# GpSimd scales the attention probabilities and ScalarE puts the causal masks into the score banks, in a one-core adaLN layer

## The chip, the cores and the metric

One core of a Trainium2 chip runs the whole kernel. The time is the device time of one execution in microseconds; the time before is the median of three runs, 708.91 us (708.11 to 711.63).

## The reference

Sixteen batches of 256 tokens with 128 features pass through one layer: adaptive layer norm and a one-head causal attention with a gated residual, then a second adaptive norm and a block "ffn" that itself holds an attention and a mixture of experts. The change is in that inner attention, with 16 query heads, 4 key and value heads, and 64 features per head:

```python
q = q * cos + _neg_half(q) * sin            # k too
qg = q.reshape(b, t, G, HKV, K)
scores = jnp.einsum('btghk,bThk->bghtT', qg, k)
mask = jnp.tril(jnp.ones((t, t), bool))
scores = jnp.where(mask, scores, -jnp.inf) / np.float32(np.sqrt(K))
p = jax.nn.softmax(scores, axis=-1)
out = jnp.einsum('bghtT,bThv->btghv', p, v).reshape(b, t, HQ * V)
return out @ wo
```

Behind it come an RMS norm, a router that picks two of eight experts per token with a capacity, the experts' three products with a gelu, and the sum of all.

## The kernel before

**Stages.** A setup (weights, modulation rows, tables), then sixteen batches in a software pipeline, then an expert stage over 39 blocks of 128 sorted rows. The batch stage is five instruction streams, one per engine, each in an order written out by hand in a string: `PE_ORDER` (line 86), `DVE_ORDER`, `ACT_ORDER`, `POOL_ORDER` and `SP_ORDER`. `work` (line 114) runs such a string once per body. A letter gives the stage of an item (a: first attention, f: projections, q: inner attention, t: output projection and routing, s: scatter of rows), and `LAG` with the marks `<` and `>` says for which batch it stands, so an item with `<<` belongs to an older batch. Semaphores join the engines.

**Inner attention.** A batch has three units (`UNITS`, line 77): units 0 and 1 are the second 128 query tokens with two of four query groups each, against 256 keys; unit 2 is the first 128 query tokens with all four groups against 128 keys. A unit has four score banks in PSUM, one per key head, 128x512 each; there is one set of four. Its items are

- `q_S` (TensorE, line 588): wait until the older unit's exponentials have left the banks (line 593), write the causal mask by a matmul of `ident_bf` with `mask_bf` (line 596), and add the scores (line 602);
- `q_m` (VectorE, line 1112): the negated maxima of a bank;
- `q_e` (ScalarE, line 805): exponentials into `probs`, with their sums, one instruction per group;
- `q_r` (VectorE, line 1120): the reciprocals of the sums;
- `q_x` (GpSimd, line 958): spread eight reciprocals over 64 columns each in `widened`;
- `q_R` (TensorE, line 627) and `q_b` (ScalarE, line 827): transpose that into a ring bank and copy it to `spread`;
- `q_T` (TensorE, line 616) and `q_c` (ScalarE, line 819): transpose the probabilities and copy them to `probsT`;
- `q_V` (TensorE, line 635): the product with the values;
- `q_o` (VectorE, line 1129): multiply that by `spread` into `attnT`.

There are four spreads in a batch, one for each of units 0 and 1 and two for unit 2. Every product but the scores lands in a ring of four PSUM banks, taken in TensorE's order (`ring_uses`, line 128). `probs`, `probsT`, `psum_of` and `rden` have two buffers, used by alternate units.

**Around it.** TensorE projects q, k and v (line 573), VectorE multiplies q and k by the rotary tables (lines 1203 and 1204), and GpSimd adds the parts (line 956). GpSimd also forms reciprocal roots (lines 937 and 939), the base rows of the output (`t_base`, from line 974) and issues the scatter of rows (line 992). The output projection is line 699. VectorE's routing is a string of small instructions (lines 1223 to 1286), each of which waits for the one before (`link`).

```python
masked = scores[kv][:, :].rearrange("p (g t) -> p g t", t=nk)[:, :, i * P:nk]
mm(masked, ident_bf[:, :], mask_bf[:, :].unsqueeze(1).to_broadcast([P, 512 // nk, P]),
   start=True, stop=False, skip_group_check=True)
```

## Time and profile before

| | |
|---|---|
| median of three runs | 708.91 us |
| the profiled execution, its own time | 710.07 us |
| its span, first to last instruction | 708.3 us |
| mean granted TensorE clock | 0.954 |
| TensorE busy, weight loads busy | 90%, 73% of the span |
| VectorE, ScalarE, GpSimd busy | 75%, 67%, 46% |

The profile is of one execution. Busy time is that of compute instructions, overlapping ones counted once. TensorE's matmuls overlap, so a run of them is shorter than their number times the mean of one. "PE" is TensorE's matmuls, "PEld" its weight loads, "DVE" VectorE, "ACT" ScalarE, "POOL" GpSimd. A group of instructions is named by its line, what it writes and what it reads.

### The profile page before, as it was taken

What the parts mean: (1) busy time and instruction counts of PE and PEld (TensorE: products, weight loads), DVE (VectorE), ACT (ScalarE), POOL (GpSimd) and SP (SyncE); (2) the same over time, 40 slices, a digit from 0 to 9 for tenths busy, and PEclk for the clock granted to TensorE, in tenths of its full rate; (3) what the DMA queues carried; (4) which work ended last, traced back from release to release, by engine and by line L of the source; (5) the groups of instructions that cost most, each with busy time, mean ns of one, the idle gap of its engine ahead of it and who ended that gap; (6) DMA issues with size and microseconds to landing.
All of it is one profiled execution on the core that took longest, in us unless ns stands there. A gap on an engine that the chain in (4) does not pass through costs nothing.

```text
span 708.3 us, 18774 instructions
## 1 busy us (share of the span) xinstructions
PE 636.7 (90%) x6009; PEld 515.1 (73%) x6009; DVE 532.9 (75%) x1661; ACT 473.3 (67%) x1760; POOL 328.1 (46%) x492
## 2 busy tenths in 40 slices
PE   4648899999999999999999999999999988619993
PEld 2536678787878787878787878787777866409993
DVE  4437776888888888888888888888887664466883
ACT  1325887777778786969687878787787766105552
POOL 1124352536463646464646455545364534322675
PEclk9769999999999999999999999999999999858997
DMA  6887300010101010101010101000010100027730
...
DMA packets 36544, 44.18 MB, mean 62 GB/s; under 512 B 4390, under 2 KB 30194, under 8 KB 36448
## 3 DMA queue, kind: packets, MB, share of 16 engines
q1 hardware_dynamic: 33152, 35.74, 16.4%
...
q8 instruction: 50, 0.82, 0.5%
q14 instruction: 46, 0.38, 0.2%
...
## 4 chain that ended last, share of the span: by engine, by line
PE 79%; DVE 5%; DMA 4%; issue 3%; POOL 3%; SPq 3%; ACT 3%; POOLq 0%; DVEq 0%; ACTq 0%
PE scores L602 13%; PE ring L625 12%; PE ring L648 11%; PE ring L573 10%; PE ring L699 8%; PE scores L755 4%; PE scores L596 4%; PE ring L633 4%; PE ring L763 2%; DMA x_in<-in_L_attn_x 2%; ACT probs L815 2%; PE ring L689 1%; PE ring L658 1%; POOL qT L956 1%; PE ring L670 1%
## 5 line engine op out<-in xcount | busy, mean ns | idle before, releaser
L815 ACT ACTIVATE probs<-scores,negmax 128x128 f32<-128x128 f32 (+1 forms) x512 | 209.1, 452 | 1.2 <-DVE negmax L1117 1.2
L1117 DVE TENSOR_REDUCE negmax<-scores 128x2 f32<-128x512 f32 (+1 forms) x192 | 121.7, 683 | 36.9 <-PE scores L602 35.7
L825 ACT COPY probsT<-ring 128x512 f32<-128x512 f32 x192 | 103.2, 591 | 61.2 <-PE ring L625 61.1
L956 POOL TENSOR_TENSOR qT<-turned 128x256 f32<-128x256 f32 x128 | 91.9, 739 | 79.1 <-DVE turned L1204 79.1
L815 ACT ACTIVATION_READ_ACCUMULATOR probs<-scores,negmax 128x1 f32 x512 | 121.7, 238 | 0.0
L625 PE MATMUL ring<-ident,probs 128*128 128x128 f32 x768 | 102.8, 276 | 4.7 <-ACT probs L815 3.5
L625 PEld LDWEIGHTS ring<-ident,probs 128*128 128x128 f32 x768 | 86.6, 142 | 22.3 <-issue 16.4
L602 PE MATMUL scores<-kT,qT 32*128 32x128 f32 (+1 forms) x2048 | 100.2, 338 | 0.0
L648 PE MATMUL ring<-probsT,vtok 128*64 128x256 f32 (+1 forms) x640 | 93.3, 429 | 0.0
L602 PEld LDWEIGHTS scores<-kT,qT 32*128 32x128 f32 x2048 | 81.1, 188 | 16.0 <-issue 13.5
L573 PE MATMUL ring<-xrT,wqkv_sb 128*128 128x256 f32 x320 | 85.9, 395 | 1.4 <-ACT probsA L851 1.4
L965 POOL COPY widened<-rden 128x512 f32<-128x512 f32 x64 | 39.2, 613 | 93.6 <-PE ring L633 52.1
L648 PEld LDWEIGHTS ring<-probsT,vtok 128*64 128x64 f32 x640 | 41.7, 136 | 35.8 <-issue 17.9
L1203 DVE TENSOR_TENSOR turned<-ring,rope 128x512 f32<-128x512 f32 x80 | 54.9, 686 | 13.9 <-PE ring L573 13.7
L573 PEld LDWEIGHTS ring<-xrT,wqkv_sb 128*128 128x128 f32 x320 | 56.5, 196 | 9.0 <-issue 2.3
L699 PE MATMUL ring<-wo_sb,attnT 128*128 128x128 f32 x512 | 61.4, 279 | 0.0
L699 PEld LDWEIGHTS ring<-wo_sb,attnT 128*128 128x128 f32 x512 | 60.1, 196 | 0.5 <-issue 0.4
L1204 DVE TENSOR_TENSOR turned<-ring,rope 128x512 f32<-128x512 f32 x80 | 54.3, 678 | 0.0
L1003 POOL DMA_INDIRECT out_dram<-qT,result_row x39 | 39.2, 1005 | 32.6 <-DVE result_row L1316 18.1
L755 PE MATMUL scores<-qT,probs 128*128 128x128 f32 x312 | 43.8, 286 | 0.0
L832 ACT COPY spread<-ring 128x512 f32<-128x512 f32 x64 | 38.0, 597 | 7.8 <-PE ring L633 7.8
L755 PEld LDWEIGHTS scores<-qT,probs 128*128 128x128 f32 x312 | 40.5, 203 | 0.0
...
## 6 DMA issues: line engine op xcount, KB each, us to landing
...
```

The source lines that it names most:

```text
L573: last = mm(bank[:, m * T:(m + 1) * T], wqkv_sb[:, columns + m * P:columns + (m + 1) * P], xrT[:, :], start=True, stop=True)
L602: last = mm(scores[kv][:, m * nk:(m + 1) * nk], qT[k][rows, g, a, i * P:(i + 1) * P], kT[k][rows, a, 0:nk], start=False, stop=a == 1, skip ...
L625: last = tr(bank[:, at:at + P], probs[p][:, kv, first:first + P], ident[:, :])
L648: last = mm(bank[K * m:K * m + K, at:at + width], vtok[k][:, kt, kv, :], probsT[p][:, kv, kt * width:(kt + 1) * width], start=kt == 0, sto ...
L699: last = mm(bank[:, i * D:(i + 1) * D], attnT[k][:, ch, i * P:(i + 1) * P], wo_sb[:, ch, :], start=ch == 0, stop=ch == NCH - 1)
L755: last = mm(scores[j % DEEP][:, m * P:(m + 1) * P], we[j % WBUFS][:, m * P:(m + 1) * P], xbT[j % 2], start=True, stop=True)
L815: last = nc.scalar.activation(probs[p][:, kv, m * nk:(m + 1) * nk], scores[kv][:, m * nk:(m + 1) * nk], ACT.Exp, bias=negmax[p][:, kv, m:m ...
L825: emptied(nc.scalar.copy(probsT[unit(u, n)[1]][:, kv, :], bank_of(f"q_T{u}{kv}", n)[:, :]), f"q_T{u}{kv}", n)
L956: last = nc.gpsimd.tensor_tensor(dst[:, a, :], by_cos[:, a, :], by_sin[:, 1 - a, :], ALU.add)
L1117: v.tensor_reduce(negmax[p][:, kv, 0:len(groups)], scores[kv][:, :].rearrange("p (g t) -> p g t", g=len(groups)), AX_X, ALU.max, negate=Tr ...
L1203: tt(by_cos[:, :, :], both, rope[:, 0:1, :].to_broadcast([P, 2, T]), ALU.mult)
L1204: emptied(tt(by_sin[:, :, :], both, rope[:, 1:3, :], ALU.mult), item, n)
```

## The change

- `q_x`, `q_R` and `q_b` go, with `widened` and `spread`. A new item `q_n` on GpSimd, one for each unit and key head, multiplies each group's part of `probs` in place by its reciprocal: two instructions of 128x256 for units 0 and 1, four of 128x128 for unit 2. The transposes `q_T` wait for `q_n`; `q_o` is a plain copy.
- The mask matmuls of `q_S` go. A new item `q_k` on ScalarE, one for each unit and key head, waits for that bank's older exponentials and copies a whole mask table (128x512, bf16; in `masks[1]` zeros stand where all keys are allowed) into the bank. The scores are added to what stands there. Once, at the start, four matmuls write a mask table into the four banks.
- VectorE makes the two mask tables in the setup.
- All four order strings are new; `SP_ORDER` and `LAG` are the same.

```diff
--- before.py
+++ after.py
@@ -75,8 +75,6 @@
 
 
 UNITS = [(1, (0, 1)), (1, (2, 3)), (0, (0, 1, 2, 3))]
-
-SPREADS = ["0", "1", "20", "21"]
 PROJECTED = ("f_k", "f_q0", "f_q1", "f_q2", "f_q3")
 
 
@@ -84,23 +82,24 @@
 
 
...
 POOL_ORDER = """
-    a_rms<< t_rms<< f_q3<< q_x21<< f_q2<< q_x20<< a_rstd> q_x0< a_rstd2< f_k< f_q0< s_send<< t_base<< q_x1<
-    f_q1<
+    q_n00<< q_n03<< f_q0<< a_rms<< t_base<<< f_q1<< q_n12<< q_n13<< q_n10<< a_rstd2< q_n11<< q_n21<< q_n22<<
+    q_n20<< t_rms<< f_q2<< q_n23<< a_rstd> f_q3<< s_send<< q_n01< q_n02< f_k<
 """
 
 SP_ORDER = """
@@ -152,7 +151,7 @@
 
 
 MAXIMA, EXPS, RECIPROCALS = places_in(DVE_ORDER, "q_m"), places_in(ACT_ORDER, "q_e"), places_in(DVE_ORDER, "q_r")
-WIDENED = places_in(POOL_ORDER, "q_x")
+NORMED, MASKS = places_in(POOL_ORDER, "q_n"), places_in(ACT_ORDER, "q_k")
 
 
 def span(start, size):
...
+        masks = [sb(f"masks{i}", [P, 512], BF16) for i in range(2)]
...
-        rden = [sb(f"rden{k}", [P, 16]) for k in range(2)]
-        widened = [sb(f"widened{k}", [P, 512]) for k in range(2)]
+        rden = [sb(f"rden{k}", [P, HKV, 4]) for k in range(2)]
         probsT = [sb(f"probsT{k}", [P, HKV, 512]) for k in range(2)]
         stage_f32 = probsT[1][:, 0, 0:2 * P].rearrange("p (m t) -> p m t", m=2)
-        spread = [sb(f"spread{k}", [P, 512]) for k in range(2)]
 
         attnT = [sb(f"attnT{k}", [P, NCH, T]) for k in range(2)]
         loaded = attnT[1][:, :, :].rearrange("p c t -> p (c t)")
@@ -357,7 +355,10 @@
         s_negmax = sem("negmax_ready")
         s_exps = sem("exponentials_ready")
         s_rden = sem("rden_ready")
...
         s_var = sem("var_ready")
         s_rstd = sem("rstd_ready")
         s_xn = sem("xn_ready")
@@ -562,6 +563,11 @@
             pe.wait_ge(s_setup_dve, SETUP_ALL)
             pe.wait_ge(s_wa, LOADED_A)
 
+            pe.wait_ge(s_maskdone, 1)
+            for kv in range(HKV):
+                last = mm(scores[kv][:, :], ident_bf[:, :], masks[1][:, :], start=True, stop=True)
+            last.then_inc(s_scorebanks, 1)
+
             def take(item, n):
 
                 wait(pe, s_free[USE[item, n] % RING], USE[item, n] // RING)
@@ -590,11 +596,7 @@
                     i, groups = UNITS[u]
                     nk = (i + 1) * P
                     pe.wait_ge(s_roped, 5 * n + (3 if u == 0 else 5))
-                    wait(pe, s_exps, all_exps(*before(u, n)))
-                    for kv in range(HKV):
-                        masked = scores[kv][:, :].rearrange("p (g t) -> p g t", t=nk)[:, :, i * P:nk]
-                        mm(masked, ident_bf[:, :], mask_bf[:, :].unsqueeze(1).to_broadcast([P, 512 // nk, P]),
-                           start=True, stop=False, skip_group_check=True)
+                    pe.wait_ge(s_masked, max(MASKS[f"q_k{u}{kv}", n] for kv in range(HKV)))
                     for m, g in enumerate(groups):
                         for a in range(2):
                             for kv in range(HKV):
@@ -617,21 +619,13 @@
                     u, kv = int(item[3]), int(item[4])
                     i, groups = UNITS[u]
                     number, p = unit(u, n)
-                    pe.wait_ge(s_exps, EXPS[f"q_e{u}{kv}", n])
+                    pe.wait_ge(s_normed, NORMED[f"q_n{u}{kv}", n])
                     at = 0
                     for kt in range(i + 1):
                         for m in range(len(groups)):
                             first = m * (i + 1) * P + kt * P
                             last = tr(bank[:, at:at + P], probs[p][:, kv, first:first + P], ident[:, :])
                             at += P
-                elif item[0:3] == "q_R":
-                    u = int(item[3])
-                    i, groups = UNITS[u]
-                    number, p = unit(u, n)
-                    pe.wait_ge(s_wide, WIDENED["q_x" + item[3:], n])
-                    for m in range(4):
-                        last = tr(bank[:, m * P:(m + 1) * P], widened[SPREADS.index(item[3:]) % 2][:, m * P:(m + 1) * P],
-                                  ident[:, :])
                 elif item[0:3] == "q_V":
                     u = int(item[3])
                     i, groups = UNITS[u]
@@ -816,6 +810,15 @@
                             probs[p][:, kv, m * nk:(m + 1) * nk], scores[kv][:, m * nk:(m + 1) * nk], ACT.Exp,
                             bias=negmax[p][:, kv, m:m + 1], accum_out=psum_of[p][:, kv, m:m + 1])
                     last.then_inc(s_exps, 1)
+                elif item[0:3] == "q_k":
+
+                    u, kv = int(item[3]), int(item[4])
+                    older, m = before(u, n)
+                    if m >= 0:
+                        act.wait_ge(s_exps, EXPS[f"q_e{older}{kv}", m])
+                    else:
+                        act.wait_ge(s_scorebanks, 1)
+                    nc.scalar.copy(scores[kv][:, :], masks[UNITS[u][0]][:, :]).then_inc(s_masked, 1)
                 elif item[0:3] == "q_c":
                     u, kv = int(item[3]), int(item[4])
                     older, m = before_last(u, n)
@@ -824,12 +827,6 @@
                     made(act, f"q_T{u}{kv}", n)
                     emptied(nc.scalar.copy(probsT[unit(u, n)[1]][:, kv, :], bank_of(f"q_T{u}{kv}", n)[:, :]),
                             f"q_T{u}{kv}", n)
-                elif item[0:3] == "q_b":
-                    part = "q_R" + item[3:]
-                    m = SPREADS.index(item[3:])
-                    taken(act, "q_V" + SPREADS[m - 2], n if m >= 2 else n - 1)
-                    made(act, part, n)
-                    emptied(nc.scalar.copy(spread[m % 2][:, :], bank_of(part, n)[:, :]), part, n)
                 elif item == "a_xnT":
                     made(act, "a_qk", n - 1)
                     made(act, "a_va", n - 1)
@@ -955,16 +952,16 @@
                     for a in range(2):
                         last = nc.gpsimd.tensor_tensor(dst[:, a, :], by_cos[:, a, :], by_sin[:, 1 - a, :], ALU.add)
                     last.then_inc(s_roped, 1)
-                elif item[0:3] == "q_x":
-
-                    u = int(item[3])
-                    m = SPREADS.index(item[3:])
-                    made(pool, "q_R" + SPREADS[m - 2], n if m >= 2 else n - 1)
+                elif item[0:3] == "q_n":
+                    u, kv = int(item[3]), int(item[4])
+                    i, groups = UNITS[u]
+                    p = unit(u, n)[1]
+                    nk = (i + 1) * P
                     pool.wait_ge(s_rden, RECIPROCALS[f"q_r{u}", n])
-                    first = 8 * int(item[4:] or 0)
-                    nc.gpsimd.tensor_copy(widened[m % 2][:, :].rearrange("p (c d) -> p c d", d=K),
-                                          rden[unit(u, n)[1]][:, first:first + 8].unsqueeze(2).to_broadcast([P, 8, K])
-                                          ).then_inc(s_wide, 1)
+                    for m in range(len(groups)):
+                        part = probs[p][:, kv, m * nk:(m + 1) * nk]
+                        last = nc.gpsimd.tensor_scalar(part, part, rden[p][:, kv, m:m + 1], None, ALU.mult)
+                    last.then_inc(s_normed, 1)
                 elif item == "t_rms":
                     rsqrt(n, rms3[:, :], ms3_eps[:, :], ms3[:, :], 1.0 / D, 1e-6, s_ms3, s_ms3eps, s_rms3)
                 elif item == "t_base":
@@ -1020,6 +1017,7 @@
 
 
             v.memset(ones_bf[:, :], 1.0)
+            v.memset(masks[1][:, :], 0.0)
             v.memset(seen_bf[:, :, :], 0.0)
             v.memset(filled_bf[:, :], 0.0)
             for k in range(2):
@@ -1060,9 +1058,13 @@
             link(ts(modT[:, 1, :], ring[0][:, NBATCH:2 * NBATCH], 1.0, None, ALU.add), s_setup_dve)
             assert count[id(s_setup_dve)] == SETUP_ALL
             dve.wait_ge(s_const, 4 * 16)
+            v.tensor_copy(ident_bf[:, :], ident[:, :])
             v.tensor_copy(mask_bf[:, :], stage_f32[:, 0, :])
+            v.tensor_copy(masks[0][:, :].rearrange("p (m t) -> p m t", t=P),
+                          stage_f32[:, 0:1, :].to_broadcast([P, 4, P]))
+            v.tensor_copy(masks[1][:, :].rearrange("p (m i t) -> p m i t", i=2, t=P)[:, :, 1, :],
+                          stage_f32[:, 0:1, :].to_broadcast([P, 2, P])).then_inc(s_maskdone, 1)
             v.tensor_copy(upper_bf[:, :], stage_f32[:, 1, :])
-            v.tensor_copy(ident_bf[:, :], ident[:, :])
             dve.wait_ge(s_wa, LOADED_A)
 
             def norm(dst, src, mv_, rstd_):
@@ -1121,28 +1123,24 @@
                     u = int(item[3])
                     number, p = unit(u, n)
                     older, m = before_last(u, n)
-                    wait(dve, s_wide, max(WIDENED[f"q_x{older}{half}", m] for half in halves(older)) if m >= 0 else 0)
+                    wait(dve, s_normed, max(NORMED[f"q_n{older}{kv}", m] for kv in range(HKV)) if m >= 0 else 0)
                     dve.wait_ge(s_exps, all_exps(u, n))
                     groups = len(UNITS[u][1])
-                    v.reciprocal(rden[p][:, 0:HKV * groups].rearrange("p (h g v) -> p h v g", h=2, v=2),
-                                 psum_of[p][:, :, 0:groups].rearrange("p (h v) g -> p h v g", h=2)).then_inc(s_rden, 1)
+                    v.reciprocal(rden[p][:, :, 0:groups], psum_of[p][:, :, 0:groups]).then_inc(s_rden, 1)
                 elif item[0:3] == "q_o":
                     u, half = int(item[3]), item[4:]
                     i, groups = UNITS[u]
                     part = f"q_V{u}{half}"
-                    over = spread[SPREADS.index(item[3:]) % 2][:, :]
                     made(dve, "t_wo0", n - 2)
-                    taken(dve, f"q_R{u}{half}", n)
                     made(dve, part, n)
                     to = attnT[k][:, :, i * P:(i + 1) * P].rearrange("p (g v) t -> p v g t", v=2)
                     if i:
                         shape = dict(v=2, g=len(groups))
-                        emptied(tt(to[:, :, groups[0]:groups[-1] + 1, :],
-                                   bank_of(part, n)[:, :].rearrange("p (v g t) -> p v g t", **shape),
-                                   over.rearrange("p (v g t) -> p v g t", **shape), ALU.mult), part, n)
+                        emptied(v.tensor_copy(to[:, :, groups[0]:groups[-1] + 1, :],
+                                              bank_of(part, n)[:, :].rearrange("p (v g t) -> p v g t", **shape)), part, n)
                     else:
-                        emptied(tt(to[:, int(half), :, :], bank_of(part, n)[:, :].rearrange("p (g t) -> p g t", t=P),
-                                   over.rearrange("p (g t) -> p g t", t=P), ALU.mult), part, n)
+                        emptied(v.tensor_copy(to[:, int(half), :, :],
+                                              bank_of(part, n)[:, :].rearrange("p (g t) -> p g t", t=P)), part, n)
                 elif item == "a_st":
                     if n > 0:
                         row_statistics(n)
```

## Rows read from the trace of the kernel before

**Rows 1.** The page: busy time of each engine; TensorE by slices.

```profile
PE 636.7 (90%) x6009; PEld 515.1 (73%) x6009; DVE 532.9 (75%) x1661; ACT 473.3 (67%) x1760; POOL 328.1 (46%) x492
...
PE   4648899999999999999999999999999988619993
```

**Rows 2.** Busy time by stretch (us, instructions in brackets), then clock, DMA share, GB/s.

```profile
100.00:120.00 20.00, 20.00 (x192) 15.90 (x191) 15.57 (x32) 16.51 (x68) 6.78 (x11) 1.00 0.05 17
214.84:318.55 103.71, 103.71 (x1031) 83.05 (x1030) 87.84 (x274) 81.37 (x308) 53.98 (x85) 1.00 0.11 31
```

**Rows 3.** Chain of waits, 140 to 300 us, line 699, first and last of five.

```profile
150.06 3.57 PE ring L699 x32
...
288.21 3.57 PE ring L699 x32
```

**Rows 4.** Waits of 140 to 520 us: total us, times, longest us.

```profile
ACT probsT L825 <- PE ring L625: 32.0, 44, 3.1
...
DVE negmax L1117 <- PE scores L602: 15.9, 22, 1.5
...
PE scores L596 <- POOL qT L956: 1.0, 1, 1.0
```

**Rows 5.** Chain of waits, 140 to 300 us, shares by line.

```profile
by line: PE scores L602 17.1%; PE ring L625 16.1%; PE ring L648 16.0%; PE ring L573 12.3%; PE ring L699 11.2%; PE scores L596 5.2%; PE ring L633 5.1%; PE ring L658 2.7%; PE ring L689 2.7%; PE ring L670 1.9%; PE ring L663 1.6%; PE ring L675 
```

**Rows 6.** Groups by shape, ScalarE's and VectorE's 512-column instructions: busy us, mean ns.

```profile
L825 ACT COPY probsT<-ring 128x512 f32<-128x512 f32 x192 | 103.2, 591 | 61.2 <-PE ring L625 61.1
...
L1140 DVE TENSOR_TENSOR attnT<-ring,spread 128x512 f32<-128x512 f32 x32 | 22.1, 690 | 18.2 <-PE ring L648 18.2
...
L1302 DVE COPY probs<-w_sb 128x512 f32 x39 | 16.7, 432 | 3.5 <-issue 3.5
...
271.88 1.56 ACT L825 COPY probsT<-ring 128x512 f32<-128x512 f32 x3 [1.18 <-PE ring L625]
```

**Rows 7.** Groups by shape, GpSimd: busy us, mean ns of one.

```profile
L965 POOL COPY widened<-rden 128x512 f32<-128x512 f32 x64 | 39.2, 613 | 93.6 <-PE ring L633 52.1 <-DVE rden L1127 41.6
...
L992 POOL DMA_INDIRECT expert_rows<-xf,scatter_idx x32 | 33.5, 1047 | 8.3 <-issue 7.5 <-POOL xf L984 0.9
...
L939 POOL TENSOR_TENSOR rstd<-var_eps,small 128x2 f32<-128x2 f32 x32 | 22.4, 700 | 2.7
...
L978 POOL TENSOR_TENSOR base_tmp<-base_tmp,h 128x256 f32<-128x256 f32 x16 | 11.7, 729 | 1.3
...
L937 POOL TENSOR_SCALAR var_eps<-mv 128x2 f32<-128x2 f32 x32 | 6.2, 193 | 30.2 <-DVE mv L1037 27.7
```

**Rows 8.** VectorE beside GpSimd: lines (ns min/median/max), timeline, groups of 140 to 520 us.

```profile
L1164 DVE TENSOR_SCALAR biasA<-biasA x16: 168/510/731, 19.2 to 475.5; 128x2 f32<-128x2 f32 x16
...
L1263 DVE TENSOR_TENSOR mine_bf<-mine,has x16: 174/175/176, 143.0 to 622.8; 128x16 bf16<-128x16 f32 x16
...
268.34 0.60 POOL L965 COPY widened<-rden 128x512 f32<-128x512 f32 x1
...
268.46 0.51 DVE L1164 TENSOR_SCALAR biasA<-biasA 128x2 f32<-128x2 f32 x1
...
L1191 DVE SCALAR_TENSOR_TENSOR h<-xn,rstd,mod_in 128x128 f32<-128x128 f32 x22 | 15.8, 758 | 0.4
...
L1187 DVE SCALAR_TENSOR_TENSOR xn<-base_all,mv,mod_in 128x128 f32<-128x128 f32 x22 | 10.7, 525 | 0.0
L1217 DVE SCALAR_TENSOR_TENSOR xf<-h,rms,g_bc 128x128 f32<-128x128 f32 x22 | 6.7, 348 | 0.6
...
L1070 DVE TENSOR_SCALAR xn<-x_in,mv,rstd 128x128 f32<-128x128 f32 x20 | 6.6, 370 | 0.0
```

**Rows 9.** Timeline of the start (start us, us), and the wide mask matmul's group.

```profile
11.42 0.23 DVE L1063 CAST mask_bf<-probsT 128x128 bf16<-128x128 f32 x1
...
11.84 0.60 DVE L1070 TENSOR_SCALAR xn<-x_in,mv,rstd 128x128 f32<-128x128 f32 x2
...
L596 PE MATMUL scores<-mask_bf,ident_bf 128*128 128x512 bf16 x64 | 16.4, 379 | 0.0
```

24 lines of the change are left out of this document (14 added, 10 removed).

## The prediction

> **What bounds the kernel now.** I read the page first. TensorE is busy 90% of the span, VectorE 75%, ScalarE 67%, GpSimd 46%, and the slices of 17.7 us show TensorE at 9 or more from the sixth to the thirty-second, so to about 560 us [rows 1]. The table of stretches sharpens it: from 100 us TensorE is busy all of the time at the full clock, and in a stretch of exactly three batches for 103.71 of 103.71 us [rows 2]. The output projection of line 699 comes back in the chain of waits every 34.5 us (138.15 us over four batches) [rows 3]: that is the period of one batch. Full rate lasts from about 100 to about 560 us, 460 us or 13.3 periods. The waits of 140 to 520 us, eleven batches, confirm it: TensorE waited for another engine 1.0 us in all, while ScalarE waited 32.0 us for transposed probabilities and VectorE 15.9 us for scores [rows 4]. So a microsecond taken from TensorE in a batch is worth one, until another engine's own work is as long. Per batch (the three-batch row over three) the demands are TensorE 34.57, VectorE 29.3, ScalarE 27.1 and GpSimd 18.0 us [rows 2].
>
> **TensorE's side.** Two things go. On the chain of waits of 140 to 300 us, all of it TensorE's, the mask matmuls ahead of the scores (line 596) have 5.2% and the transposes of the spreads (line 633) 5.1% [rows 5]. These 160 us are 4.63 periods, so the masks cost 1.80 us a batch and the spreads 1.76. Together 3.55 us: TensorE needs 31.0 us a batch. The transposes of the probabilities, the value products and the projections stay as they are.
>
> **ScalarE's side.** Four copies of spreads go: a 128x512 copy has a mean of 0.59 us, and three in a row take 1.56 [rows 6], so I count 0.55 each, 2.2 us a batch. Twelve copies of a mask into a score bank come, 128x512 from bf16 in SBUF to PSUM. No row has that pair. Bounds from the copies out of PSUM: 0.49 us, the step from one to the next in that run ((1.56 - 0.59)/2), and 0.59 us; a tenth more for writing a bank makes 0.65 the high end. I take 0.55, as the width is what the copies share: 6.6 us. ScalarE comes to 27.1 - 2.2 + 6.6 = 31.5 us (30.8 to 32.7). It is no longer an engine with slack. The mask copy also stands behind the exponentials in ScalarE's queue, and the scores of the next unit on TensorE wait for the last of four; what queues behind that wait is all of TensorE. Before, the matmul mask stood there, about as long, so the loop from exponentials to next scores keeps its length; what changes is that ScalarE must now be on time for it.
>
> **GpSimd's side.** The four widenings go (0.61 us each, 2.4 us). Thirty-two scalings come in each batch: sixteen of 128x256 and sixteen of 128x128, in place, with a column of reciprocals. No row has such a shape. Low end: the copy of 512 columns is 0.613 us and the scaling of two columns 0.193 us [rows 7], so a column costs (0.613 - 0.193)/510 = 0.82 ns, and 256 columns 0.40, 128 columns 0.30 us. High end: a tensor_tensor of 256 columns, 0.73 us, and half-way from there to the two columns 0.46 us for 128. I take the low end, since copy and scaling have one input stream each: 16 x 0.70 = 11.2 us (high end 19.0). GpSimd comes to 18.0 - 2.4 + 11.2 = 26.8 us (34.6 at the high end, which alone would be the old period). What queues behind the scalings on GpSimd is the rotation sums for q and k, the gates and the row scatters.
>
> **VectorE's side.** The last step (lines 1140 and 1144) becomes a copy. Its input stays in PSUM, and the product takes 0.69 us; the only cheaper row of this width, 0.43 us, is a copy within SBUF [rows 6]. I take no change (bounds 0 and -1.0 us a batch). The reciprocals keep their count. What does change is the neighbour. A scaling of two columns on line 1164 takes 0.168 us at its fastest and 0.510 in the median; at 268.46 us it takes 0.51 and ends just as GpSimd's copy of 268.34 ends. Line 1191 has the shape of line 1217, which is at 0.348 us, and a mean of 0.758 in the full-rate stretch [rows 8]. So such instructions of VectorE stand still while a GpSimd instruction on SBUF runs. The Trainium skill (SBUF — State Buffer, Who interferes with whom) says the same in general: GpSimd shares a pair of SBUF ports with VectorE as an exclusive lock, held for a whole instruction. By that rule the scalings are not free for VectorE, and the trace agrees.
>
> Twenty-two small instructions of a batch have SBUF operands only (routing, ranks, scores) and hardly meet GpSimd today: they stand at 0.15 to 0.19 us, like line 1263, which is 174 to 176 ns in all sixteen batches [rows 8]. GpSimd's time on SBUF operands will be 26.8 less the two row scatters (2.1 us in all) and the four reciprocal roots (0.19 and 0.70 us each, 3.6 us) [rows 7], so 21 of 33 us, 0.65. A random arrival waits for half of a 0.35 us instruction: 22 x 0.65 x 0.17 = 2.4 us. The six wide ones that are not at 0.758 yet (lines 1070, 1187 and 1217, two each at 0.370, 0.525 and 0.348) have 2.1 us to lose in all; a third of it is 0.7. VectorE comes to 29.3 + 3.1 = 32.4 us, the largest demand of the four. If all met a scaling (0.34 us each, and the wide ones all at 0.758), it would be 29.3 + 7.5 + 2.1 = 38.9.
>
> **Start and end.** TensorE now waits for the mask tables before its first transpose, and seeds the four score banks. VectorE's casts for the tables stand ahead of the first normalisation at 11.84 us, which TensorE waits for; a cast of 128 columns is 0.23 us, the two wide ones maybe 0.6 together. A mask matmul of 512 columns is 0.38 us, four 1.5 [rows 9]. About 2 us late, or 0 if the idle shares of the first slices (4, 6, 4 tenths busy) take it up. At the end the last unit's chain has four scalings in it that were beside it: 1.5 us. Together +3.5 (0 to 4). The expert stage (from 640 us) doesn't change, nor do any DMAs.
>
> **The sum.** Period: VectorE's 32.4 us, plus 0.8 us, half of the 1.4 us a batch that it waits for scores today (15.9 us over eleven [rows 4]), because four engines at 27 to 32 us of 33 no longer have room to be early for each other. That gives 33.2 us. Change: 13.3 x (33.2 - 34.55) + 3.5 = -14.5 us. The profiled execution took 710.07 us for a span of 708.3, so it would take 695.5; the median is 1.2 below that execution, so I forecast 694.
>
> **Rivals**, by the same sum (708.9 + 3.5 + 13.3 x (period - 34.55)):
>
> *The lock on VectorE decides (0.20).* It sits in the routing blocks: each small instruction is linked to the next (line 1015), so after the first wait they fall in step with GpSimd and each waits for a whole scaling. With two thirds of the 9.6 us, VectorE has 35.7 us of work: 728 us. It passes the old period once more than about 5.2 of those 9.6 us come true, with no other waits. For it: lines 1164 and 1191 stand at the waiting value already. Against it: the order of work may keep them apart, as it does for the routing now.
>
> *GpSimd's price (0.13).* Scalings at the tensor_tensor price give GpSimd 34.6 us plus its waits, a period near 35.3: 722 us. For it: the arithmetic rows on GpSimd are at 0.73 us for 256 columns [rows 7]. Against it: the copy of 512 in 0.61.
>
> The Trainium skill (GPSIMD Engine Reference, Performance versus the Vector engine) puts a tight one-input loop at 769 ns for 512 elements; by that figure a scaling of 256 would be an estimated 0.57 us and GpSimd near 31 us, but the copy row, 0.613 us for 512, is faster than that.
>
> *The locks hardly meet (0.12).* ScalarE and TensorE set the period at 31.5 us: 672 us. For it: TensorE has no waits today, so the order can be kept that tightly. Against it: ScalarE had 7.4 us a batch to spare when that was so.
>
> *All gain given back (0.10).* Period 34.1 to 34.5 through missed hand-overs at the scores: 706 to 712 us, 709 in the middle, no change that can be told.
>
> **How the numbers follow.** My case (0.45) spans periods of 32.4 to 34.0 us, 684 to 705 us. A measurement of this kernel tells about 0.5%, 3.5 us, from no change. Faster: 0.45 + 0.12 = 0.57; same 0.10; slower 0.33. The range 670 to 724 us takes in the clean case and GpSimd's price and cuts the far ends of the lock and of a gain without any stall.
>
> **What would show it.** Right: line 699 comes back every 33.2 us; TensorE's busy share of the full-rate stretch falls below 1 for the first time, with waits for masks or for scaled probabilities; scalings at 0.40 and 0.30 us; mask copies at 0.55; lines like 1263 up from 0.175 towards 0.35; ScalarE near 31.5 us a batch. Wrong: small VectorE instructions unchanged and a period near 31.5; or scalings above 0.6 us; or VectorE busy in all of the stretch with a period above 34.6.

## The result, and the profile after

The kernel became slower: 833.62 us (832.67 to 834.0), beside 710.27 us (708.11 to 711.98) for the kernel before, a ratio of 1.174 (1.170 to 1.178). Some executions of a kernel run in a slower state at a lower clock; a time below is the median of all runs with their lowest and highest, and a ratio compares fast runs alone. The forecast was 694.0 us, with a range of 670 to 724.

The page of the changed kernel, busy time and four of the rows of its 40 slices:

```profile
PE 625.9 (75%) x5565; PEld 507.6 (61%) x5565; DVE 548.7 (66%) x1664; ACT 538.5 (65%) x1888; POOL 671.0 (81%) x940
...
PE   4587798969696869696969696869596958644994
...
DVE  4475576868586858595949595858583835255884
...
POOL 1158899898989999999898989898989898631675
PEclk9887899989798979897989898989999989776998
```

GpSimd went from 328.1 to 671.0 us of work [rows 1]. It alone is at 8 or 9 tenths from the fourth slice to the thirty-fourth, while TensorE, which stood at 9 for twenty-seven slices [rows 1], now swings between 6 and 9. The granted clock falls below 1 where it does (0.887 over the span, 0.954 before). That comes with the waits: without the scalings (e3_narrow, below) the clock from 200 to 500 us is 1.00, here it is 0.90. But it also lengthens the work: the projections' matmul of line 579 has a mean of 473 ns, where 395 stood before.

The page's chain of work that ended last, by engine and by line, and the groups by shape (busy us, mean ns of one):

```profile
POOL 48%; PE 20%; DVE 17%; issue 9%; ACT 3%; DMA 1%; SPq 1%; POOLq 0%; DVEq 0%; ACTq 0%
POOL probs L963 32%; POOL qT L953 4%; PE scores L749 4%; PE ring L579 4%; DVE negmax L1119 2%; PE scores L604 2%; PE ring L627 2%; DVE attnT L1142 2%; PE ring L757 2%; POOL expert_rows L989 1%; POOL rstd L936 1%; POOL base_tmp L975 1%; POOL base_tmp L978 1%; POOL xf L981 1%; POOL rms L936 1%
```

```profile
L963 POOL TENSOR_SCALAR probs<-probs,rden 128x256 f32<-128x256 f32 x256 | 234.2, 934 | 8.9 <-DVE rden L1129 8.6
L963 POOL TENSOR_SCALAR probs<-probs,rden 128x128 f32<-128x128 f32 x256 | 150.1, 610 | 0.0
...
L821 ACT CAST scores<-masks 128x512 f32<-128x512 bf16 x192 | 111.6, 651 | 0.0
```

The scalings (line 963) take 0.934 and 0.610 us, where the forecast had 0.40 and 0.30; "scalings above 0.6 us" was one of its signs of being wrong. That is 384.3 us, 24.0 in a batch.

The timeline of GpSimd through one period (start us, us), with all the scalings in it; the reciprocal roots, two sums, the base rows and the row scatters are left out:

```profile
259.99 1.45 POOL L953 TENSOR_TENSOR qT<-turned 128x256 f32<-128x256 f32 x2
261.42 2.38 POOL L963 TENSOR_SCALAR probs<-probs,rden 128x128 f32<-128x128 f32 x4
...
268.82 3.66 POOL L963 TENSOR_SCALAR probs<-probs,rden 128x256 f32<-128x256 f32 x4
272.46 1.40 POOL L953 TENSOR_TENSOR kT<-turned 128x256 f32<-128x256 f32 x2
273.85 3.87 POOL L963 TENSOR_SCALAR probs<-probs,rden 128x256 f32<-128x256 f32 x4
277.70 1.40 POOL L953 TENSOR_TENSOR qT<-turned 128x256 f32<-128x256 f32 x2
...
281.72 0.61 POOL L971 TENSOR_TENSOR base_tmp<-xf,drop_score 128x256 f32<-128x256 f32 x1 [1.53 <-DVE drop_score L1272]
...
286.10 5.43 POOL L963 TENSOR_SCALAR probs<-probs,rden 128x256 f32<-128x256 f32 x6
...
292.60 8.79 POOL L963 TENSOR_SCALAR probs<-probs,rden 128x256 f32<-128x256 f32 x14
...
302.43 1.45 POOL L953 TENSOR_TENSOR qT<-turned 128x256 f32<-128x256 f32 x2
```

The pattern repeats after 302.43 - 259.99 = 42.4 us. The scalings in it are 2.38 + 3.66 + 3.87 + 5.43 + 8.79 = 24.1 us, and GpSimd waited once for another engine, 1.53 us. An engine whose queue is that full sets the period, and whoever needs it waits behind the scalings. The timeline of TensorE gives the same period by the output projection (line 693), seven batches apart, (499.59 - 200.13)/7 = 42.8 us (34.5 before [rows 3]), and the table of stretches shows GpSimd as the fullest engine:

```profile
200.13 3.73 PE L693 MATMUL ring<-wo_sb,attnT 128*128 128x128 f32 x32
...
499.59 3.73 PE L693 MATMUL ring<-wo_sb,attnT 128*128 128x128 f32 x32
```

```profile
200.00:500.00 300.00, 237.95 (x2211) 191.64 (x2210) 218.41 (x639) 218.21 (x775) 276.20 (x394) 0.90 0.08 25
```

The waits (total us, times, longest us) are not where one would look first:

```profile
PE ring L700 <- DVE xf L1215: 101.8, 16, 7.1
...
DVE xf L1215 <- POOL rms L936: 87.3, 16, 9.2
...
PE ring L627 <- POOL probs L963: 29.4, 26, 2.2
```

Only 29.4 us are waits of TensorE's transposes for scaled probabilities. The larger part, 101.8 us, is the wait for `xf` ahead of the routing. VectorE makes `xf` from the reciprocal root of line 936, and that small instruction (0.72 us) stands in GpSimd's queue between blocks of scalings. So three engines stand behind one queue, and the change looks, in the waits alone, like a fault of the routing. Whether another place for that root in GpSimd's queue would win anything was not tried; the queue itself is busy 276 of 300 us.

### The profile page after: what moved, and what is told of

Same layout as the page of the kernel before. It is cut to its first block, busy times and chain, and to the rows that moved or that the text cites. A ratio compares the mean times of both kernels' runs of the same rounds, so it can differ in the third digit from the quotient of the medians.

```text
span 832.2 us, 18270 instructions
## 1 busy us (share of the span) xinstructions
PE 625.9 (75%) x5565; PEld 507.6 (61%) x5565; DVE 548.7 (66%) x1664; ACT 538.5 (65%) x1888; POOL 671.0 (81%) x940
## 4 chain that ended last, share of the span: by engine, by line
POOL 48%; PE 20%; DVE 17%; issue 9%; ACT 3%; DMA 1%; SPq 1%; POOLq 0%; DVEq 0%; ACTq 0%
POOL probs L963 32%; POOL qT L953 4%; PE scores L749 4%; PE ring L579 4%; DVE negmax L1119 2%; PE scores L604 2%; PE ring L627 2%; DVE attnT L1142 2%; PE ring L757 2%; POOL expert_rows L989 1%; POOL rstd L936 1%; POOL base_tmp L975 1%; POOL base_tmp L978 1%; POOL xf L981 1%; POOL rms L936 1%
## 5 line engine op out<-in xcount | busy, mean ns | idle before, releaser
L963 POOL TENSOR_SCALAR probs<-probs,rden 128x128 f32<-128x128 f32 (+1 forms) x512 | 383.9, 772 | 8.9 <-DVE rden L1129 8.6
L828 ACT COPY probsT<-ring 128x512 f32<-128x512 f32 x192 | 110.2, 608 | 72.3 <-PE ring L627 71.3
L627 PE MATMUL ring<-ident,probs 128*128 128x128 f32 x768 | 120.7, 293 | 37.0 <-POOL probs L963 29.4
L627 PEld LDWEIGHTS ring<-ident,probs 128*128 128x128 f32 x768 | 94.3, 151 | 71.7 <-issue 57.7
L821 ACT CAST scores<-masks 128x512 f32<-128x512 bf16 x192 | 111.6, 651 | 0.0
L579 PE MATMUL ring<-xrT,wqkv_sb 128*128 128x256 f32 x320 | 108.1, 473 | 0.8 <-ACT xrT L882 0.7
L700 PE MATMUL ring<-ident,xf 128*128 128x128 f32 x32 | 10.3, 424 | 101.8 <-DVE xf L1215 101.8
L1215 DVE SCALAR_TENSOR_TENSOR xf<-h,rms,g_bc 128x128 f32<-128x128 f32 x32 | 22.7, 749 | 87.3 <-POOL rms L936 87.3
L579 PEld LDWEIGHTS ring<-xrT,wqkv_sb 128*128 128x128 f32 x320 | 70.6, 239 | 11.6 <-issue 2.4
L1201 DVE TENSOR_TENSOR turned<-ring,rope 128x512 f32<-128x512 f32 x80 | 54.7, 684 | 33.8 <-PE ring L579 23.6
```

Source lines behind the costliest of these rows:

```text
L579: last = mm(bank[:, m * T:(m + 1) * T], wqkv_sb[:, columns + m * P:columns + (m + 1) * P], xrT[:, :], start=True, stop=True)
L627: last = tr(bank[:, at:at + P], probs[p][:, kv, first:first + P], ident[:, :])
L821: nc.scalar.copy(scores[kv][:, :], masks[UNITS[u][0]][:, :]).then_inc(s_masked, 1)
L828: emptied(nc.scalar.copy(probsT[unit(u, n)[1]][:, kv, :], bank_of(f"q_T{u}{kv}", n)[:, :]), f"q_T{u}{kv}", n)
L963: last = nc.gpsimd.tensor_scalar(part, part, rden[p][:, kv, m:m + 1], None, ALU.mult)
L1201: tt(by_cos[:, :, :], both, rope[:, 0:1, :].to_broadcast([P, 2, T]), ALU.mult)
```

## The experiments

Table 1. The time, the period (rows of the output projection, five to nine batches apart) and busy time in the stretch of 200 to 500 us, each from that kernel's own profile. "Scalings" names what GpSimd does with the probabilities.

| kernel | scalings | masks | time, us | period | TensorE | VectorE | ScalarE | GpSimd |
|---|---|---|---|---|---|---|---|---|
| before | none | TensorE | 710 | 34.5 | 300 | 255 | 235 | 156 |
| after | 32, by column | ScalarE | 833.6 | 42.8 | 238 | 218 | 218 | 276 |
| e5_scale_only | 32, by column | TensorE | 836.9 | 42.7 | 247 | 217 | 176 | 278 |
| e2_constant | 32, by 1.0 | ScalarE | 803.5 | 41.2 | 243 | 225 | 224 | 268 |
| e3_narrow | 12 of 2 columns | ScalarE | 687.4 | 32.7 | 287 | 264 | 282 | 161 |
| e11_narrow_te_masks | 12 of 2 columns | TensorE | 682.7 | 33.5 | 294 | 257 | 223 | 159 |
| e1_tt_bank | 12 products | ScalarE | 740.0 | 36.8 | 267 | 273 | 253 | 226 |
| e5b_tt_scale_only | 12 products | TensorE | 724.4 | 35.9 | 277 | 281 | 210 | 227 |
| e10_tt_group | 32 products | TensorE | 779.2 | 41.1 | 256 | 262 | 181 | 225 |
| e4b_masks_only | none | ScalarE | 773.4 | 37.6 | 271 | 231 | 271 | 144 |
| e6_apart | 32, not in place | ScalarE | 1009.8 | 53.8 | 200 | 163 | 173 | 218 |
| e8_diagonal | diagonal squares | TensorE | 865.7 | 45.1 | 271 | 196 | 170 | 160 |

### Are the scalings the cause, and what of them

**e3_narrow** leaves the scalings nearly out. It and e11 leave out the division by the sums.

```diff
-                    for m in range(len(groups)):
-                        part = probs[p][:, kv, m * nk:(m + 1) * nk]
-                        last = nc.gpsimd.tensor_scalar(part, part, rden[p][:, kv, m:m + 1], None, ALU.mult)
-                    last.then_inc(s_normed, 1)
+                    part = probs[p][:, kv, 0:2]
+                    nc.gpsimd.tensor_scalar(part, part, 1.0, None, ALU.mult).then_inc(s_normed, 1)
```

> One scaling of 2 columns by a constant for each bank, 12 small instructions a batch in place of 32 wide ones (it leaves the division by the sums out). Everything else of the change stays. Theory 'price': GpSimd has about 18 us a batch, the period falls to what ScalarE, TensorE and VectorE need, 31.5 to 33 us, the time to 670 to 695. Rival 'order': the new order of work itself is slow, the time stays over 710.

Measured 687.38 us (683.51 to 693.88), ratio 0.971 (0.964 to 0.978). Everything else of the change is in this kernel, its order strings too, and it is faster than before. So the new order strings are not what made it slow, and the scalings' time on GpSimd accounts for all of the loss and more: 833.6 - 687.4 = 146 us. ScalarE, at 282 of 300 us, is now nearly as full as TensorE.

**e2_constant** scales by 1.0 in place of the column of reciprocals; it leaves out the division by the sums too.

```diff
-                        last = nc.gpsimd.tensor_scalar(part, part, rden[p][:, kv, m:m + 1], None, ALU.mult)
+                        last = nc.gpsimd.tensor_scalar(part, part, 1.0, None, ALU.mult)
```

> The 32 scalings multiply by the constant 1.0 in place of the column of reciprocals, all waits kept (it leaves the division by the sums out of the inner attention). If reading the column is what makes them slow, they fall to the copy's slope, 0.40 and 0.30 us, and the time to about 700 us. If the scaling in this form is slow in itself, they stay at 0.93 and 0.61 us and the time at 834. In between, the slope and the constant of a duration tell the two parts.

Measured 803.5 us in one run, with 0.859 and 0.534 us an instruction. The slope between the two widths is (859 - 534)/128 = 2.54 ns a column, and with the reciprocals it is (934 - 610)/128 = 2.53. The column operand adds some 0.076 us an instruction; the price for each column is the same with and without it.

**e6_apart** writes the scaled probabilities to `probsT`, so that nothing is done in place. That needs one more wait, for the value product that last read that buffer.

```diff
+                    for w_ in halves(older):
+                        made(pool, f"q_V{older}{w_}", b)
...
-                        last = nc.gpsimd.tensor_scalar(part, part, rden[p][:, kv, m:m + 1], None, ALU.mult)
+                        last = nc.gpsimd.tensor_scalar(to, part, rden[p][:, kv, m:m + 1], None, ALU.mult)
```

> The 32 scalings write into the buffer of the transposed probabilities in place of their own input, with one more wait, for the value product that last read that buffer. If working in place is what makes a scaling dear, 256 and 128 columns fall from 0.93 and 0.61 us towards 0.40 and 0.30; if not, they stay, and so does the time, 830 to 850 us.

Measured 1009.8 us in one run. Its group, the 256-column form:

```profile
L967 POOL TENSOR_SCALAR probsT<-probs,rden 128x256 f32<-128x256 f32 x256 | 232.6, 923 | 109.8 <-PE ring L642 105.8 <-DVE rden L1133 3.9
```

The instruction costs the same (923 ns), with VectorE busy only 54% of the stretch (163 of 300 us). So neither the place nor a busier VectorE makes the price. The time was expected at 830 to 850 us: the extra wait was mis-sized. GpSimd stood 105.8 + 66.1 = 171.9 us for the value products, a full queue with a wait in it.

**e7_prices** runs thirty GpSimd instructions one after another in the setup of the kernel before, three widths of five operations, twice.

```diff
+                for w in (128, 256, 512):
+                    nc.gpsimd.tensor_scalar(b[:, 0:w], a[:, 0:w], r[:, 0:1], None, ALU.mult).then_inc(s_probe, 1)
+                    steps.append(0); pool.wait_ge(s_probe, 2 + len(steps))
```

> Prices alone: the kernel before, with thirty GpSimd instructions in its setup, one after the other, while VectorE has little to do. Widths 128, 256 and 512, two rounds, of: scaling by a column, scaling by a constant, copy, product with a spread column, product of two tensors. If the 2.5 ns a column of the scalings (0.93 and 0.61 us for 256 and 128) is GpSimd's own, 512 columns by a column take 1.55 to 1.6 us here, and by a constant 1.5; the copy takes 0.61, the spread product 1.05, the product 1.28. If VectorE's contention made them slow in the changed kernel, scalings are at 0.3, 0.4 and 0.6 here.

The lines of that stretch, each with min/median/max ns, which here are 128, 256 and 512 columns: scaling by a column, scaling by 1.0, copy, product with one reciprocal spread over each half, product of two whole tiles.

```profile
L941 POOL TENSOR_SCALAR widened<-widened,rden x3: 615/924/1564, 8.1 to 9.8; 128x128 f32<-128x128 f32 x1, 128x256 f32<-128x256 f32 x1, 128x512 f32<-128x512 f32 x1
L944 POOL TENSOR_SCALAR widened<-widened x3: 574/851/1491, 11.5 to 13.1; 128x128 f32<-128x128 f32 x1, 128x256 f32<-128x256 f32 x1, 128x512 f32<-128x512 f32 x1
L947 POOL COPY widened<-widened x3: 288/403/617, 14.6 to 15.4; 128x128 f32<-128x128 f32 x1, 128x256 f32<-128x256 f32 x1, 128x512 f32<-128x512 f32 x1
L950 POOL TENSOR_TENSOR widened<-widened,rden x3: 400/613/1040, 16.2 to 17.3; 128x128 f32<-128x128 f32 x1, 128x256 f32<-128x256 f32 x1, 128x512 f32<-128x512 f32 x1
L956 POOL TENSOR_TENSOR widened<-widened,zeros x3: 454/724/1262, 18.4 to 19.8; 128x128 f32<-128x128 f32 x1, 128x256 f32<-128x256 f32 x1, 128x512 f32<-128x512 f32 x1
```

In quiet, the 256-column scaling is 924 ns, as in the full pipeline (934). A column costs 0.84 ns in a copy ((617 - 403)/256), 1.67 in a spread product, 2.10 in a product of two tiles and 2.50 in a scaling. The scaling, with one input stream, costs more than either product.

### Is there a cheaper form, and what does it do to VectorE

**e1_tt_bank** uses the spread product: one instruction for a whole bank.

```diff
-                    for m in range(len(groups)):
...
+                    bank = probs[p][:, kv, :].rearrange("p (g t) -> p g t", t=nk)
+                    by = rden[p][:, kv, 0:len(groups)].unsqueeze(2).to_broadcast([P, len(groups), nk])
+                    nc.gpsimd.tensor_tensor(bank, bank, by, ALU.mult).then_inc(s_normed, 1)
```

> The same scaling as one tensor_tensor per bank, with the reciprocals spread by the access pattern (stride 0): 12 instructions of 512 columns a batch in place of 32. Theory 'price' (GpSimd's own duration of the scalings sets the period): the nearest row, line 974 of before, has 0.61 us for 256 columns with such a spread operand, so about 1.05 us for 512, 12.6 us a batch in place of 24; GpSimd falls from 39.6 to about 28 us, the period from 42.4 to 33 to 35, the time to 700 to 730 us. Rival 'lock' (the durations are stretched by VectorE's hold on SBUF): longer instructions hold VectorE longer, the sum stays, 800 us or more. Rival 'order' (the hand-overs of the new order cost the time): 790 us or more.

Measured 739.96 us (736.0 to 745.07), ratio 1.041 (1.033 to 1.049). The product has a mean of 1.058 us, 12.7 us a batch in place of 24.0, and GpSimd falls to 226 of 300 us. The time lies above the 700 to 730 us that the price alone was expected to give. VectorE is now the fullest engine, and its work in the span rose from 548.7 to 597.0 us. The line of its second normalisation, min/median/max ns, and a stretch of the two engines' timelines:

```profile
L1184 DVE SCALAR_TENSOR_TENSOR xn<-base_all,mv,mod_in x32: 258/1075/1173, 29.9 to 524.7; 128x128 f32<-128x128 f32 x32
```

```profile
270.81 3.13 POOL L963 TENSOR_TENSOR probs<-probs,rden 128x512 f32<-128x512 f32 x3 [0.55 <-DVE rden L1128]
...
270.92 2.12 DVE L1184 SCALAR_TENSOR_TENSOR xn<-base_all,mv,mod_in 128x128 f32<-128x128 f32 x2
```

Two instructions that take 0.26 us each at their fastest take 2.12 us together beside three products of GpSimd. In the changed kernel the same instruction (line 1185) has a median of 345 ns.

**e5_scale_only** and **e5b_tt_scale_only** put the masks back on TensorE, the first with the scalings, the second with the products of e1.

```diff
-                    pe.wait_ge(s_masked, max(MASKS[f"q_k{u}{kv}", n] for kv in range(HKV)))
+                    wait(pe, s_exps, all_exps(*before(u, n)))
+                    for kv in range(HKV):
+                        masked = scores[kv][:, :].rearrange("p (g t) -> p g t", t=nk)[:, :, i * P:nk]
+                        mm(masked, ident_bf[:, :], mask_bf[:, :].unsqueeze(1).to_broadcast([P, 512 // nk, P]),
+                           start=True, stop=False, skip_group_check=True)
```

> The changed kernel with the masks written by TensorE again; the 32 scalings stay on GpSimd. Theory 'price': GpSimd sets the period with 39.6 us of work whatever else moves, so the time stays at 834 us within 1.5%. Rival 'the mask copies and their hand-overs cost part of it': 770 to 800 us.

> As e1_tt_bank, with the masks written by TensorE again. In e1_tt_bank VectorE is busy 91% of the full-rate stretch and its two-input instructions wait for the 1.06 us scalings. If that is what holds the period at 37.6 us, the masks do not matter: 740 us within 1.5%. If ScalarE's copies held it, the time falls to 710 to 720.

e5 took 836.88 us in one run, with GpSimd at 278 of 300: with that queue full, who writes the masks changes nothing. e5b took 724.36 us (723.49 to 726.14), ratio 1.019 (1.014 to 1.023), with VectorE at 281 of 300. It is the fastest form found that keeps the division on GpSimd, 16 us below e1 and still 1.9% above the kernel before. It lies between what the two theories had (740, and 710 to 720): VectorE has as much work in it as in e1 (595.4 and 597.0 us of the span), so that work is not all that holds e1, and ScalarE's mask copies cost there too.

**e10_tt_group** is e5b with one product for each group, so that what VectorE waits for is half or a quarter as long.

```diff
+                    for m in range(len(groups)):
+                        part = probs[p][:, kv, m * nk:(m + 1) * nk]
+                        last = nc.gpsimd.tensor_tensor(part, part, rden[p][:, kv, m:m + 1].to_broadcast([P, nk]), ALU.mult)
```

> e5b_tt_scale_only with one spread product for each group of queries in place of one for each bank: 32 instructions of 0.61 and about 0.39 us, 16 us of GpSimd a batch in place of 12.7, but each wait of VectorE ends sooner. If the length of what VectorE waits for decides, VectorE's 34.0 us a batch fall by 1 to 2 us and the time to 705 to 717. If the number of GpSimd's microseconds decides, VectorE waits longer in sum: 730 to 745 us.

Measured 779.19 us (777.34 to 781.02), ratio 1.096 (1.092 to 1.099), outside both expectations. The products cost 621 and 409 ns, 246.7 us in all against 198.9, and VectorE's work is 600.7 us for 595.4 in e5b. A row of each engine's timeline shows why shorter products spared VectorE nothing:

```profile
250.68 2.31 POOL L961 TENSOR_TENSOR probs<-probs,rden 128x256 f32<-128x256 f32 x4
...
250.14 2.95 DVE L1228 TENSOR_TENSOR picked<-small,idxf 128x32 f32<-128x32 f32 x1
```

A routing instruction of VectorE, 0.19 us at its fastest in the changed kernel (line 1235), stands through four products that follow one another without a gap. It has a mean of 2949 ns from 200 to 500 us, and 675 in e5b. No engine is full in this kernel (VectorE 262, TensorE 256 of 300 us): what grew is the time of VectorE's routing, a chain of small instructions each of which waits for the one before. That this is the whole of the 55 us above e5b was not shown.

**e9_locks** measures by itself the hold, a VectorE instruction's standing still beside a GpSimd instruction, in the setup of the kernel before: GpSimd runs eight scalings, then eight spread products, then eight copies, each of 512 columns, and VectorE beside each a chain of four instructions, repeated six times.

```diff
+                    link(tt(spread[1][:, 0:2], spread[0][:, 0:2], spread[0][:, 2:4], ALU.mult))
+                    link(ts(spread[1][:, 4:6], spread[0][:, 0:2], 1.0, None, ALU.mult))
+                    link(tt(spread[1][:, 128:256], spread[0][:, 128:256], spread[0][:, 256:384], ALU.mult))
+                    last = ts(spread[1][:, 384:512], spread[0][:, 384:512], 1.0, None, ALU.mult)
```

> The lock alone: in the setup of the kernel before, GpSimd runs eight scalings by a column, then eight spread products, then eight copies, all of 512 columns; beside each run VectorE does chains of four linked instructions: a product of two tensors of 2 columns, a scaling of 2, a product of 128, a scaling of 128. From the traces of after and e1_tt_bank I expect: beside scalings, VectorE's products keep 0.16 and 0.3 us and its scalings wait for the end of GpSimd's instruction; beside spread products, all four wait (up to 1.0 us); beside copies, the scalings wait. If the lock held for any pair, all would wait in all three parts.

VectorE's lines (min/median/max ns), first beside the scalings (8.1 to 21.2 us), then beside the copies (34.1 to 39.6 us):

```profile
L1065 DVE TENSOR_TENSOR spread<-spread x6: 169/170/177, 9.8 to 18.1; 128x2 f32<-128x2 f32 x6
L1066 DVE TENSOR_SCALAR spread<-spread x6: 481/482/483, 10.0 to 18.3; 128x2 f32<-128x2 f32 x6
L1067 DVE TENSOR_TENSOR spread<-spread x6: 291/292/293, 10.5 to 18.8; 128x128 f32<-128x128 f32 x6
L1068 DVE TENSOR_SCALAR spread<-spread x6: 574/575/578, 10.9 to 19.1; 128x128 f32<-128x128 f32 x6
...
L1067 DVE TENSOR_TENSOR spread<-spread x2: 579/579/579, 35.7 to 37.7; 128x128 f32<-128x128 f32 x2
```

Its timeline beside the products, and at the end, from 31 us, with GpSimd idle:

```profile
22.51 1.03 DVE L1065 TENSOR_TENSOR spread<-spread 128x2 f32<-128x2 f32 x1 [2.80 <-POOL widened L945]
23.57 0.17 DVE L1066 TENSOR_SCALAR spread<-spread 128x2 f32<-128x2 f32 x1
23.78 1.01 DVE L1067 TENSOR_TENSOR spread<-spread 128x128 f32<-128x128 f32 x1
24.82 1.02 DVE L1068 TENSOR_SCALAR spread<-spread 128x128 f32<-128x128 f32 x1
...
31.26 0.17 DVE L1066 TENSOR_SCALAR spread<-spread 128x2 f32<-128x2 f32 x1
...
31.79 0.23 DVE L1068 TENSOR_SCALAR spread<-spread 128x128 f32<-128x128 f32 x1
```

Beside the scalings the two-input instructions keep the 0.17 and 0.29 us that they take with GpSimd idle, and the one-input ones take 0.48 and 0.57 in place of 0.17 and 0.23. Beside the products and the copies both kinds wait, up to 1.03 us beside a product of 1.04.

This does not show that the number of inputs decides. The chain fell in step with GpSimd: it starts again every 1.66 us, just as the scalings do, so each instruction met its scaling six times at the same place. The place matters: beside the products line 1066 always begins 0.03 us before a product does (23.57 us for 23.60), and never waits (0.17 us). And in the changed kernel itself, where the places are others, instructions with two inputs in SBUF do wait beside scalings:

```profile
L1280 DVE TENSOR_TENSOR filled_bf<-filled_bf,mine_bf x16: 161/295/466, 165.8 to 748.1; 128x8 bf16<-128x8 bf16 x16
...
L1189 DVE SCALAR_TENSOR_TENSOR h<-xn,rstd,mod_in x32: 337/352/612, 30.2 to 592.0; 128x128 f32<-128x128 f32 x32
```

Line 1280 takes 0.30 us in place of 0.16 in each of the eleven batches in which it begins 0.08 to 0.09 us after a scaling of 0.6 us, and it ends 0.22 us before that scaling does. In ten batches the first of line 1189's two instructions, beside a scaling, takes 0.61 us, and the second 0.34; the median of 352 ns hides that. What the traces do show is a difference in length. One scaling does not hold VectorE for its whole time: line 1067 of e9 runs from 10.53 to 10.82 us at full speed, within this scaling:

```profile
9.79 1.56 POOL L943 TENSOR_SCALAR widened<-widened,rden 128x512 f32<-128x512 f32 x1
```

A product holds it to its end, and a row of products through to the last of them (e10). That fits a VectorE with 548.7 us of work in the changed kernel and 597.0 in e1; why a scaling holds for a part of its time only stays open.

### What the masks are worth

**e4b_masks_only** is the kernel before with the masks written by ScalarE, and its spreads kept. A first form, e4_masks_only, with a second mask table of 512 columns, did not fit into SBUF and gave no time.

```diff
-                    wait(pe, s_exps, all_exps(*before(u, n)))
-                    for kv in range(HKV):
...
+                    pe.wait_ge(s_masked, max(MASKS[f"q_k{u}{kv}", n] for kv in range(HKV)))
```

> The kernel before with only the masks moved to ScalarE, each copy right behind the exponentials of its bank in the old order (the mask of unit 2 is read from the small table). TensorE loses 1.8 us a batch (32.8 left); ScalarE gets twelve copies at the 0.65 us of line 821 of after, 27.1 + 7.8 = 34.9 us. Theory 'ScalarE takes over': the time stays within 2% of before or gets longer, 705 to 735 us. Rival 'the masks are worth their 1.8 us': 688 us.

Measured 773.38 us (771.54 to 775.11), ratio 1.089 (1.084 to 1.093): 64 us slower, where 705 to 735 us were expected. ScalarE's timeline shows how a mask copy stands between two banks' exponentials, and a row of TensorE's waits (total us, times, longest us) what follows from that:

```profile
302.57 0.21 ACT L822 ACTIVATION_READ_ACCUMULATOR probs<-scores,negmax 128x1 f32 x1
302.82 0.59 ACT L837 CAST scores<-mask_bf 128x512 f32<-128x512 bf16 x1
303.34 0.47 ACT L822 ACTIVATE probs<-scores,negmax 128x256 f32<-128x256 f32 x1
```

```profile
PE scores L609 <- ACT scores L835: 37.3, 31, 3.1
```

TensorE and ScalarE are both at 271 of 300 us, 34 us of work in a period of 37.6, and TensorE waits 37.3 us for masks in the span. So two nearly full engines that hand over to each other miss each other by 3.6 us a batch. The order strings were those of before with the copies put in. In the order strings of the change the same move cost 16 us beside the products (e1, e5b), and beside the two-column scalings nothing that can be told, as the next run shows.

**e11_narrow_te_masks** is e3 with the masks on TensorE, by the diff of e5.

> The run with twelve scalings of two columns (687.4 us), with the causal masks written by TensorE again. As there, the division by the sums is left out. It prices the change's other half by itself: what it is worth to have the masks on ScalarE once GpSimd's work is gone. If a microsecond taken from TensorE is worth one until another engine's own work is as long: TensorE needs 34.57 - 1.76 = 32.8 us a batch and has no slack, ScalarE about 25, so the period is 33.0 to 33.6 us and the time 690 to 700 us, 3 to 12 us above the run with ScalarE's masks. Rival: the masks on ScalarE cost more in the hand-over from exponentials to mask to scores than TensorE saves, as they did by 16 us where GpSimd's one product per bank stood (740.0 against 724.4); then this run is faster than 687, at 675 to 685 us.

Measured 682.71 us (679.19 to 685.75), ratio 0.959 (0.953 to 0.965), against 687.4 (683.5 to 693.9) for e3. 690 to 700 us were expected, and 675 to 685 by the rival that the hand-over costs more than TensorE saves; the rival came closer. The period in the middle is longer (33.5 for 32.7 us), as TensorE's extra work says, and the time is not. So the masks on ScalarE bring nothing that can be told even with the scalings gone. The gain that was there, 29 us beside the 712.12 us of the kernel before on that run's chip, came with the removal of the spreads and of their products on VectorE, the missing division and the new order strings, which were not told apart.

### Another way to divide

**e8_diagonal** was meant to let TensorE divide at no cost: GpSimd makes diagonal squares of reciprocals, and the transposes of the probabilities become products with them.

```diff
-                            last = tr(bank[:, at:at + P], probs[p][:, kv, first:first + P], ident[:, :])
+                            last = mm(bank[:, at:at + P], probs[p][:, kv, first:first + P],
+                                      diag[:, kv, m * P:(m + 1) * P], start=True, stop=True)
```

> A version meant to beat both: the probabilities are left alone; GpSimd writes, per bank, the reciprocals on the diagonals of 128x128 squares (a spread product with the identity: 256 columns in units 0 and 1, 512 in unit 2, 9.1 us a batch in place of 24), and TensorE's transposes become products with them. Masks on TensorE. A product of 128 f32 columns has the step of a transpose (line 693: 3.57 us for 32). TensorE 32.8 us, GpSimd 25, VectorE 29 and less waiting than in e5b_tt_scale_only (12.7 us of spread products, VectorE 34.0 us a batch). Theory 'VectorE's waits for GpSimd's two-input instructions are the rest of the loss': 695 to 712 us. Rival 'the order of work holds it': 720 to 730.

Measured 865.71 us (865.26 to 865.82), ratio 1.218 (1.215 to 1.222), where 695 to 712 us were expected.

Its groups by shape (busy us, mean ns | idle before):

```profile
L625 PE MATMUL ring<-diag,probs 128*128 128x128 f32 x1536 | 212.5, 289 | 4.0 <-DVE turned L1198 3.0 <-ACT probsT L827 0.5 <-DVE h L1202 0.5
...
L965 POOL TENSOR_TENSOR diag<-ident,rden 128x256 f32<-128x256 f32 x128 | 76.5, 614 | 75.3 <-PE ring L625 71.7 <-DVE rden L1125 3.6
L965 POOL TENSOR_TENSOR diag<-ident,rden 128x512 f32<-128x512 f32 x64 | 65.9, 1050 | 122.8 <-PE ring L625 122.8
```

TensorE runs 1536 matmuls here where the transposes were 768 (line 627 of the changed kernel): a product of two f32 tiles is two instructions, a transpose one. That is 212.5 us of matmuls for 120.7 or less. GpSimd waits 71.7 + 122.8 = 194.5 us for the transposes to give the one set of squares back. Both costs were missed; how much each has of the 865 us was not separated.

## Why the prediction was wrong

**The step that failed** is GpSimd's side: "I take the low end, since copy and scaling have one input stream each: 16 x 0.70 = 11.2 us (high end 19.0)". The scalings measure 24.0 us a batch. By the step's own sum GpSimd then needs 18.0 - 2.4 + 24.0 = 39.6 us, and the stretch of 200 to 500 us shows 276.20/300 x 42.78 = 39.4. With 3.4 us of waits and gaps this is the period. The price is GpSimd's own: it is the same in quiet (e7) and out of place (e6), 0.076 us less without the column (e2), and with the scalings gone the time is 687 us (e3).

**How the bounds went wrong.** Both ends came from other operations, and the price lay outside them: 0.93 us for 256 columns, where the copy gave 0.40 and the product of two tiles 0.73. That a product, with its second stream, must cost more than a scaling was taken for granted in the forecast, and e7 shows the reverse. The narrow scaling of 0.193 us [rows 7] told the constant only, since two columns tell nothing of a slope. The Trainium skill's figure for a tight unrolled loop (GPSIMD Engine Reference, Performance versus the Vector engine: 769 ns for 512 elements), by the forecast's estimate 0.57 us for 256 columns, was nearer than the value taken, and 0.934 is still well above it.

**The rival** "GpSimd's price" (0.13, 722 us) names the mechanism that came true, with a period set by GpSimd; its size was off, 35.3 us for 42.8. It was held down by the copy's price, when what stood against it was no row of the operation itself.

**The sum.** With the measured period it gives 708.9 + 3.5 + 13.3 x (42.8 - 34.5) = 823 us, where 833.6 was measured. The 13.3 periods are TensorE's full stretch. GpSimd's, slices 4 to 34 of 20.8 us, is 645 us or 15.1 periods, which gives 838. One small slip stands in the forecast's own sum: half of the 1.4 us that VectorE waits for scores is 0.7 and not 0.8, worth 1.3 us of the time.

**VectorE.** The forecast had 32.4 us a batch; 218.41/300 x 42.78 = 31.1 was measured, where 29.3 stood before. So the waits for GpSimd came to about 1.8 us and not 3.1, and they fell elsewhere. From 200 to 500 us line 1072, a one-input normalisation, has a mean of 992 ns where its twin on line 1070 had 370 [rows 8]: 1.2 us a batch, where the forecast had 0.7 for all the wide instructions:

```profile
L1072 DVE TENSOR_SCALAR xn<-x_in,mv,rstd 128x128 f32<-128x128 f32 x14 | 11.4, 992 | 0.0
```

Line 1189, the twin of line 1191, fell from 758 ns [rows 8] to a mean of 475. The forecast had taken from the rows, and from the Trainium skill (SBUF — State Buffer, Who interferes with whom), that the hold lasts for a whole GpSimd instruction. Beside the products of e1 and e9 it does; one scaling holds for a part of its time only. The page also says that a VectorE instruction with two SBUF inputs contends with a GpSimd instruction that reads SBUF; lines 1189 and 1280 agree (0.61 us for 0.34, 0.30 for 0.16), and line 1067 of e9, at full speed within a scaling, does not (0.29). The rival "the lock on VectorE decides" had its case with the products, where VectorE is at 273 and 281 of 300 us (e1, e5b), not with the scalings of this change.

**TensorE and ScalarE.** TensorE's demand was forecast at 31.0 us; in e3, where the clock is full, 286.89/300 x 32.7 = 31.3. ScalarE's was forecast at 31.5 with mask copies of 0.55 us; they have a mean of 0.651, the stated high end, and the demand is 218.21/300 x 42.78 = 31.1. What the forecast gave the masks, 1.80 us a batch off TensorE, does not come back as time even in e3 against e11, though the period in the middle is 0.8 us shorter. It said that a microsecond from TensorE is worth one "until another engine's own work is as long"; ScalarE, at 94% in e3, is that engine.

**VectorE's last step and the start.** The plain copy on line 1142 takes 0.68 us for 0.69 before, as forecast. In the timeline of the start the four seeding matmuls take 1.86 us from 12.12 us, and TensorE's first product of a batch starts 1.2 us later (13.78 for 12.58 us); 2 was forecast.
